# A small projection in a state-space kernel contracts over 128 rows in place of 16

### What is the reference?

```python
B, L, D = 4, 1024, 256;  E = 512;  D_STATE = 16;  DT_RANK = 16
xdb = jnp.einsum('ble,re->blr', u, xpw)            # 16 + 2 * 16 = 48 rows
dt_in, Bm, C = jnp.split(xdb, [DT_RANK, DT_RANK + D_STATE], axis=-1)
dt = jax.nn.softplus(jnp.einsum('blr,er->ble', dt_in, dtw) + dtb)
def step(h, inp):
    dt_t, B_t, C_t, u_t = inp
    h = jnp.exp(dt_t[..., None] * A) * h + (dt_t * u_t)[..., None] * B_t[:, None, :]
    return (h, jnp.einsum('ben,bn->be', h, C_t))
_, ys = lax.scan(step, h0, xs)
...
return jnp.einsum('ble,de->bld', (y + u * Dp) * silu(z), opw)
```

### What was edited?

The weights of the x projection are laid out with 128 output rows: its 48 rows, repeated. The weights of the dt projection get 112 rows of zeros below their 16. The x projection then writes 128 rows, ScalarE copies 128, and the dt projection contracts over 128. The rows that are stored for B and C are those of before. The scratch that GpSimd has for its own DMA descriptors is halved, to 4096 bytes.

```diff
+ROWS_FULL = P
...
-            wx, wdt, xdb = early.sb("wx", [P, EC, ROWS]), early.sb("wdt", [RANK, INNER]), early.sb("xdb", [ROWS, TOK])
+            wx, wdt = early.sb("wx", [P, EC, ROWS_FULL]), early.sb("wdt", [ROWS_FULL, INNER])
+            xdb = early.sb("xdb", [ROWS_FULL, TOK])
...
-                    i = pe.matmul(to[0:ROWS, :], wx[:, c, :], uu[v % 2][:, c, :], start=(c == 0), stop=(c == EC - 1))
+                    i = pe.matmul(to[:], wx[:, c, :], uu[v % 2][:, c, :], start=(c == 0), stop=(c == EC - 1))
...
-                    i = pe.transpose(first_rows(t, slice(0, ROWS)), xdb[:, t * P:(t + 1) * P], ident[0:ROWS, 0:ROWS])
+                    i = pe.transpose(first_rows(t, slice(0, ROWS)), xdb[0:ROWS, t * P:(t + 1) * P], ident[0:ROWS, 0:ROWS])
...
-                    pe.matmul(to[:], wdt[:, c * P:(c + 1) * P], xdb[0:RANK, :], start=True,
+                    pe.matmul(to[:], wdt[:, c * P:(c + 1) * P], xdb[:], start=True,
                               stop=True).then_inc(dt_full, 1)
...
-                act.activation(xdb[:], work_bank("xdb", v, 0)[0:ROWS, :], ACT.Copy).then_inc(xdb_made, 1)
+                act.activation(xdb[:], work_bank("xdb", v, 0)[:], ACT.Copy).then_inc(xdb_made, 1)
...
-        "w_x": a["x_proj_w"].transpose(0, 2, 1),
-        "w_dt": a["dt_proj_w"].transpose(0, 2, 1),
+        "w_x": np.take(a["x_proj_w"], np.arange(ROWS_FULL) % ROWS, axis=1).transpose(0, 2, 1),
+        "w_dt": np.pad(a["dt_proj_w"].transpose(0, 2, 1), ((0, 0), (0, ROWS_FULL - RANK), (0, 0))),
...
-    nc = bacc.Bacc("TRN2", target_bir_lowering=False, num_devices=CORES, dynamic_dma_scratch_size=8192)
+    nc = bacc.Bacc("TRN2", target_bir_lowering=False, num_devices=CORES, dynamic_dma_scratch_size=4096)
```

More of the change, by code:

```diff
@@ L288, in build @@
                     s3_sb, nf_sb = early.sb("w3_scale", [P, DIM]), early.sb("norm_f", [P, DIM])
-        keep.sb("early", [P, 2 * DC * INNER + len(PE_CONV) * TAPS * P + DC * TOK + 3 * EC * TOK + EC * ROWS + INNER + TOK
+        keep.sb("early", [P, 2 * DC * INNER + len(PE_CONV) * TAPS * P + DC * TOK + 3 * EC * TOK + EC * ROWS_FULL + INNER + TOK
                           + GROUP * TOK])
```

### What does the profiler show before the change?

How to read it: one execution, slowest core, us unless ns; L and a number is a source line. 1 busy time by engine, 2 the same in 40 slices (tenths; PEclk the granted TensorE clock), 3 DMA queues, 4 the chain that set the end, 5 groups by cost and what they waited for, 6 DMA issues and landing times. The chain is left out here.

```text
span 1104.9 us, 16890 instructions; the slowest of 8 cores (1098.9 to 1104.9 us)
## 1 busy us (share of the span) xinstructions
PE 981.3 (89%) x6214; PEld 792.1 (72%) x6214; DVE 862.0 (78%) x948; ACT 780.3 (71%) x1514; POOL 562.6 (51%) x191
## 2 busy tenths in 40 slices
PE   5878989998999989999999889994859869899997
PEld 2467678866797678867887678854756458788886
DVE  3797699877978598778988598869988699985414
ACT  5876886788757986888867987877448697832431
POOL 1066558754676367754666477643642018890000
PEclk9899999998999899998999999997989689999999
DMA  6600147003430148002510247002474172076000
GB/s 178 171 23 1 4 74 227 13 1 42 128 102 1 23 77 236 1 3 40 169 60 1 23 115 198 1 3 39 154 238 143 22 180 88 9 251 191 1 1 21
DMA packets 66131, 89.84 MB, mean 81 GB/s; under 512 B 46400, under 2 KB 52800, under 8 KB 59264
## 3 DMA queue, kind: packets, MB, share of 16 engines
q1 hardware_dynamic: 62384, 77.20, 26.9%
q0 software_dynamic: 3664, 11.53, 3.3%
HBM read 85.58 MB, written 3.26 MB: 80 GB/s over the span
## 5 line engine op out<-in xcount | busy, mean ns | idle before, releaser
L1511 POOL TENSOR_TENSOR hx<-hx,c_all 128x2048 f32<-128x2048 f32 x84 | 382.1, 4551 | 101.2 <-DVE hx L1374 97.4
L807 PE MATMUL bank<-diag_b,dtuT 128*128 128x128 f32 x2048 | 271.1, 293 | 31.3 <-DVE hlast L1366 16.7
L807 PEld LDWEIGHTS bank<-diag_b,dtuT 128*128 128x128 f32 x2048 | 262.4, 208 | 50.6 <-issue 49.1
L1374 DVE TENSOR_TENSOR_SCAN hx<-hx,hlast,bank 128x512 f32<-128x512 f32 x192 | 230.5, 1260 | 51.6 <-PE bank L807 41.5
L1498 POOL TENSOR_TENSOR hx<-dtu,b_all 128x2048 f32<-128x2048 f32 x31 | 145.1, 4682 | 231.2 <-DVE hx L1402 94.0
L776 PE MATMUL bank<-ident,hx 128*128 128x128 f32 x1792 | 222.4, 279 | 15.1 <-POOL hx L1511 15.1
L776 PEld LDWEIGHTS bank<-ident,hx 128*128 128x128 f32 x1792 | 205.9, 144 | 29.5 <-POOL hx L1511 21.1
L1124 ACT ACTIVATE hx<-dt,aneg 128x512 f32<-128x512 f32 x336 | 213.6, 711 | 0.1
L1374 DVE TENSOR_TENSOR_SCAN hx<-hx,bank 128x512 f32<-128x512 f32 x144 | 165.0, 1201 | 51.0 <-PE bank L807 37.3
L1072 ACT ACTIVATE scaled<-dtuT,b_columns 128x128 f32<-128x128 f32 x448 | 133.8, 391 | 0.2
L1124 ACT ACTIVATE bank<-dt,aneg 128x512 f32<-128x512 f32 x112 | 74.7, 684 | 29.2 <-DVE hx L1374 29.0
(11 more groups left out here) (150 smaller groups left out, 1284.4 us busy)
## 6 DMA issues: line engine op xcount, KB each, us to landing
c_all<-bc_rows SPq DMA_DIRECT2D x28, 1024.0 KB, 11.5
diag_b<-diag_rows SPq DMA_DIRECT2D x14, 1024.0 KB, 6.9
b_all<-bc_rows SPq DMA_DIRECT2D x8, 1024.0 KB, 15.8
c_all<-h_dram SPq DMA_DIRECT2D x8, 1024.0 KB, 9.3
h_True<-h_dram POOLq DMA_DIRECT2D x2, 4096.0 KB, 21.3
win<-w_in_dram SPq DMA_DIRECT2D x4, 1024.0 KB, 12.0
c_all<-w_dram SPq DMA_DIRECT2D x3, 1024.0 KB, 10.3
w_True<-w_dram POOLq DMA_DIRECT2D x3, 1024.0 KB, 15.3
```

Of the source, the lines that this page charges most:

```text
L807: i = pe.matmul(to, dtuT[:, t, c * P:(c + 1) * P], diag_b[DIAG_GROUPS.index(g)][:, n * NT + t, :], start=True, stop=True)
L1374: dve.tensor_tensor_scan(buf[:, n, :], buf[:, n, :], slot[n][:], start, ALU.mult, ALU.add).then_inc(scan_done, 1)
L1511: pool.tensor_tensor(buffer(u, k)[:], buffer(u, k)[:], c_all[g][:], ALU.mult).then_inc(hc_pool, 1)
```

### How long did it take before?

| | before |
|---|---|
| median of the runs | 1106.41 us |
| profiled execution, time and span | 1106.65 us, 1104.9 us |
| mean granted TensorE clock, this core | 0.945 |
| busy: PE, DVE, ACT, POOL | 89%, 78%, 71%, 51% |
| x projection L706, 8 records of one stage | 3.60 us |
| dt projection L722 | x64, 40.0 us, mean 735 ns (587 to 1218) |
| loads of wx and wdt, x4 each | 96.0 and 32.0 KB |
| loads through the queue of GpSimd (q0) | 11.53 MB |

### What was predicted before the run?

TensorE was taken to set the pace near the dt projection, its lost time largely passed to the scans. Of 23.5 us returned over seven later stages, some 45%, about 10 us, reaches the end: 1096 us, range 1086 to 1105 us.

### Did it help?

Run time went down by 1.1%.

The changed kernel takes 1094.12 us in the median of 4 runs (1093.63 to 1095.90), the kernel before 1106.22 us in 4 runs (1105.83 to 1106.57). The ratio is 0.989, with a 95% interval from 0.9878 to 0.9903. In the profiled executions the mean of the 8 core spans went from 1102.7 to 1091.3 us (the single cores gained 5.6 to 16.3 us), and the mean granted clocks, which were 0.943 to 0.950, are 0.957 to 0.965.

The account below looks back on a forecast made before the run.

Parts of the forecast that it names:

- the clock answers to the 16 rows and not to idle time: Behind the dt projection: the fall between 2.4 and 1.2 GHz answers to the 16 rows; with 128 rows it should stay up.
- The first half: At the dt tiles: the granted clock fell to 0.72 and 0.60 because of 16 rows, with TensorE busy 2.98 of 3.30 us.
- The second half: Later products of 128 rows: idle time does not drop the clock, 1.00 with TensorE busy only 3.22 of 5.50 us.
- cost nothing in themselves: In both projections: a matmul's time goes with its 512 columns, so 128 rows and 128 outputs add no time.
- the smaller scratch would hold up the loads of GpSimd by 15 us: Risk at the last 11.5 MB of weights: held back 15 us; if the clock gives back little, the kernel takes 1112 us.
- 1.98 us at full clock: Second pair of dt tiles, third stage: expected to fall from 3.15 us to 1.98 us.
- 3.57 us for the 32 records: The 32 products behind the second pair: expected to fall from 6.18 us to 3.57 us at full clock.
- 23.5: TensorE's time returned in us, the differences of pair and following products added over the seven later stages.
- some 45%: Share of TensorE's returned 23.5 us counted as reaching the end, as VectorE and ScalarE are nearly full just afterwards.
- the forecast gain of 10 us: Whole kernel: about 10 us sooner, some 45% of the 23.5 us; chance of faster 0.80.
- The sum: Clock differences at the second pair and following products: 3.8 us in one stage, 23.5 us over the seven later stages.

### Why was the prediction right, and where it missed?

**The cause.** The kernel gained 12.1 us (1106.22 to 1094.12) because TensorE's clock no longer falls behind the dt projection. With 16 rows the granted clock was 0.60 in the 6.20 us after the dt tiles, a mixture of the levels 2.4 and 1.2 GHz; with 128 rows it is 1.00. The 32 records there, which the change doesn't touch, went from 6.18 to 3.73 us. With only the contraction of the dt projection widened, over rows of zeros, the cores whose mean clock was 0.935 or more had a median span of 1090.75 us, against 1102.4 us with the kernel before and 1090.9 us with the full change.

**Few rows drop the clock behind the dt projection; but a wait drops it as well.** The prediction said that the clock answers to the 16 rows and not to idle time, because it fell with TensorE busy 2.98 of 3.30 us in products of 16 rows, but was 1.00 with it busy 3.22 of 5.50 us in products of 128 rows. The first half was right: with 128 rows the clock held, across the same wait of 0.67 us between the two pairs of dt tiles. The Trainium skill (page "TensorE: Matmul & The Clock Gate", Part 1, "What's actually happening") says that the gate goes by how busy TensorE has been recently. By that sentence taken as busy time alone the clock should have held; the 2.98 of 3.30 us show that the rows in use count as well, and here the measurement decides. The second half was misread: the stretch of 5.50 us ends at 266.00 us, and the clock fell right behind it. Before the change TensorE stood idle for 2.28 us up to 265.68, after it for 4.04 us up to 262.85, and these are the three microseconds that follow, before and after (length, busy us of PE, PEld, DVE, ACT, POOL; granted clock; share of DMA; GB/s):

```profile
266.00:269.00 3.00, 3.00 (x17) 3.00 (x16) 3.00 (x4) 2.44 (x8) 2.22 (x1) 0.52 0.77 115
...
263.00:266.00 3.00, 3.00 (x15) 3.00 (x16) 3.00 (x4) 3.00 (x11) 2.04 (x1) 0.50 0.74 55
```

Idle time thus drops the clock in both kernels, with products of 128 rows. The forecast didn't suffer from the misreading, as VectorE was busy for all 3.00 us.

**The added rows, outputs, weight loads and smaller scratch cost nothing in themselves.** So the prediction said, and it was nearly right. The first pair of dt tiles takes 1.92 us with 128 rows, 1.98 us with 16. The eight records of the x projection take 3.67 us with 128 outputs, 3.60 us with 48. With everything of the change but the 128 rows of the dt projection, the clock fell as before (32 records in 6.34 us), and the cores at 0.935 or more had 1103.4 and 1102.95 us in two series, against 1102.4 and 1102.35 us before. The prediction feared that the smaller scratch would hold up the loads of GpSimd by 15 us. The two of 4 MB landed after 21.3 us before and 18.0 us after the change on core 0, 19.5 and 20.8 us on core 5.

**What TensorE gets back was sized from the wrong rows.** The prediction counted the second pair of dt tiles as 1.98 us at full clock, as the first pair takes. It takes 2.25 us at full clock, before (second stage) and after. It also took 3.57 us for the 32 records, from a stretch of the last stage; here they take 3.73. So TensorE got back 20.6 us over the seven later stages on core 0, and not 23.5.

**The share that reaches the end was too small.** The prediction said some 45%, from the near-full VectorE and ScalarE just after the dt tiles and their group. The intervals from one stage's second pair to the next one's, from stage 2 on, got shorter by 11.1 us in all (sum of the drops of the medians over the cores: 0.33, 1.93, 1.79, 1.76, 1.21, 1.93, and 2.14 us for the stretch from stage 8 to the end), which is 54% of 20.6. By single cores the share varies much, as their spans shrank by 5.6 to 16.3 us. The mechanism can be read off the third stage of core 0: the scan waits for the pair and the first products, so it starts 2.00 us sooner of 3.35 returned; the other products come sooner than scans of 1.28 us can use them, and VectorE then waits 0.75 us for ScalarE. The two errors pulled in opposite directions, and that the forecast gain of 10 us came so near the measured 12.1 owes something to luck, as no row gave the 45%.

**One term was missing.** The sum left out the first stage. There the 20 records behind the dt tiles fell from 4.40 us to 3.16 us on core 0, and the second pair of stage 2 starts 0.7 us sooner (medians of the 8 cores 129.53 and 128.83 us, which is less than the cores differ among themselves).

**Where TensorE waits longer, the clock falls later, and that costs nothing.** After the change TensorE is idle for longer once its products are made. In stage 6 of core 0 the kernel before had a clock of 1.00 from 625 to 635 us. The windows view of the changed kernel:

```profile
612.00:619.00 7.00, 6.27 (x43) 4.96 (x43) 3.02 (x4) 6.76 (x11) 3.40 (x1) 1.00 0.67 78
619.00:625.00 6.00, 2.39 (x22) 2.20 (x20) 5.00 (x4) 6.00 (x12) 0.00 (x0) 0.97 1.10 55
625.00:635.00 10.00, 9.63 (x59) 9.50 (x60) 10.00 (x12) 9.46 (x22) 8.20 (x4) 0.67 0.81 74
```

TensorE was busy 2.39 of 6.00 us, and then the mean clock was 0.67 for 10 us; but VectorE was busy all 10.00 us of them, and the stage's interval is as short as the others' (120.79 us on this core, where those of stages 2 to 5 are 120.80 to 120.88 us).

### What carries over to other kernels?

A small contraction woven between dense ones can slow the dense ones behind it: look for groups of the same line that take up to twice their usual time, and at the granted clock beside them, before blaming the neighbour's own duration. Padding the contraction with zero rows cost no time in the products (1.98 us before, 1.92 after, for four records) and held the clock; half of the array did so in 5 of 32 cases only. It doesn't help where the clock falls behind a wait. What it is worth is not the time TensorE gets back but how much sooner the first operand that another engine waits for is made.

### What did the runs show of the hardware?

- The clock fell in a stretch in which TensorE was busy nine tenths of the time (2.98 of 3.30 us), because its products used 16 of 128 rows. With 64 rows it fell in 27 of 32 passes of the dt projection (8 cores, stages 2 to 5), with 128 rows in none, and rows that multiply zeros by zeros count like others.
- The clock also fell behind a wait, with products of 128 rows: to 0.52 over the 3.00 us after an idle time of 2.28 us, and to 0.50 after one of 4.04 us.
- Where the fall begins differs between stages and cores of one execution: before the change the second pair took from 2.25 to 3.75 us on core 0, with the same instructions.
- On the second chip two cores of a die could be held at a granted clock of at most 0.81 from about 695 to 850 us, lower still behind idle time (0.50 from 760 to 770 us on core 4), while the other two of the same die reached 1.00. The kernel with only the rows of the dt projection changed, windows view of cores 5 and 6 (one line each):

```profile
700.00:750.00 50.00, 49.09 (x249) 35.13 (x248) 32.31 (x29) 34.25 (x58) 24.87 (x7) 0.81 0.10 5
...
700.00:750.00 50.00, 43.07 (x266) 31.22 (x264) 39.55 (x33) 39.95 (x75) 26.72 (x6) 0.99 0.18 23
```

  The interval from stage 6 to 7 on cores 4 and 5 was 126.9 us against 120.7 on the others. The Trainium skill (the same page, Part 1, "Seeing it yourself") tells of a peak-current limit that takes a whole die to 13/16 of the clock. The level agrees with the 0.81 here; that it takes the whole die does not, since cores 6 and 7 kept 0.99.
